# A gated cross-attention and 8-bit FFN block: order of products and value products changed, start-up transfers on two queues, last entries' FFN steps regrouped

**Profile.** How to read it: one execution, slowest core, us unless ns; L and a number is a source line. 1 busy time by engine, 2 the same in 40 slices (tenths; PEclk the granted TensorE clock), 3 DMA queues, 4 the chain that set the end, 5 groups by cost and what they waited for, 6 DMA issues and landing times.

```text
span 250.9 us, 4099 instructions
## 1 busy us (share of the span) xinstructions
PE 164.7 (66%) x1403; PEld 73.3 (29%) x1403; DVE 148.3 (59%) x336; ACT 119.0 (47%) x168; POOL 101.4 (40%) x190
## 2 busy tenths in 40 slices
PE   2533558849678578775769878756975759773513
PEld 1300232314342322342325233422341315251311
DVE  5529817746786656858693547675677562526130
ACT  2330027978378845534566434453455555631301
POOL 4489625514155802613289023502250260445340
PEclk9999995797999977979995558995699997967575
DMA  5555696980006341000525210000000000000000
GB/s 164 106 167 110 178 258 182 252 168 0 5 13 76 93 123 44 3 3 1 65 45 150 66 44 21 3 3 3 21 5 1 5 25 3 21 0 21 0 22 21
DMA packets 18936, 15.61 MB, mean 62 GB/s; under 512 B 2226, under 2 KB 18628, under 8 KB 18916
## 3 DMA queue, kind: packets, MB, share of 16 engines
q1 hardware_dynamic: 17472, 14.63, 24.2%
q10 hardware_dynamic: 1444, 0.72, 1.0%
HBM read 5.65 MB, written 1.05 MB: 27 GB/s over the span
## 4 chain that ended last, share of the span: by engine, by line
PE 32%; DVE 29%; SPq 13%; issue 10%; DMA 5%; ACT 4%; POOL 4%; POOLq 1%; ACTq 0%; DVEq 0%
DVE nmx L769 15%; SPq L260 8%; PE ps_exp L973 5%; PE ps_max L965 5%; PE ps_max L1043 4%; PE ps_max L1061 4%; DMA rows<-negm 4%; PE ps_max L1005 4%; PE ps_pv L994 3%; DVE hs L831 3%; DVE hb L826 3%; PE ps_exp L1051 2%; DVE x_sb L838 1%; DMA probs<-in_mask_Bx1x_fk 1%; ACT probs L611 1%
## 5 line engine op out<-in xcount | busy, mean ns | idle before, releaser
L769 DVE TENSOR_REDUCE nmx<-ps_max 128x2 f32<-128x512 f32 x128 | 82.2, 685 | 63.7 <-PE ps_max L965 63.7
L611 ACT ACTIVATE probs<-ps_exp 128x1024 f32<-128x1024 f32 x64 | 64.8, 1015 | 43.7 <-PE ps_exp L973 43.5
L994 PE MATMUL ps_pv<-probs,v_aug 128*32 128x256 f32 x512 | 46.9, 443 | 7.0 <-ACT yT L645 3.2
L965 PE MATMUL ps_max<-rows 64*128 64x256 bf16 x256 | 30.2, 320 | 15.7 <-DVE nmx L769 7.3
L973 PE MATMUL ps_exp<-rows 64*128 64x256 bf16 x256 | 28.9, 310 | 6.7 <-DMA rows<-negm 5.7
L353 POOL TENSOR_SCALAR rstd<-mv 128x1 f32<-128x1 f32 (+1 forms) x13 | 3.2, 244 | 64.4 <-DVE mv L817 50.5
L965 PEld LDWEIGHTS ps_max<-rows 64*128 64x128 bf16 x256 | 12.5, 106 | 26.4 <-DVE nmx L769 9.6
L1043 PE MATMUL ps_max<-w1T,yT 128*128 128x512 bf16 x32 | 13.4, 518 | 10.0 <-DVE x_sb L812 5.2
L600 ACT ACTIVATE negm<-ps_pv 32x256 bf16<-32x256 bf16 x16 | 5.9, 369 | 29.1 <-PE ps_pv L1025 29.1
L826 DVE SCALAR_TENSOR_TENSOR hb<-hb,ps_max 128x512 f32<-128x512 f32 x16 | 10.9, 678 | 13.9 <-ACT hb L653 13.9
L994 PEld LDWEIGHTS ps_pv<-probs,v_aug 128*32 128x32 f32 x512 | 11.1, 115 | 24.4 <-issue 17.0
(11 more groups left out here) (125 smaller groups left out, 240.4 us busy)
## 6 DMA issues: line engine op xcount, KB each, us to landing
rows<-parts SPq DMA_DIRECT2D x36, 128.0 KB, 2.4
w_nat<-in_L_ffn_W SPq DMA_DIRECT2D x8, 256.0 KB, 4.9
rows<-parts SPq DMA_DIRECT2D x21, 64.0 KB, 2.1
out<-x_sb SPq DMA_DIRECT2D x8, 128.0 KB, 1.7
mask_b<-in_mask_Bx1x_fk SPq DMA_DIRECT2D x1, 768.0 KB, 4.8
rows<-aug_m SPq DMA_DIRECT2D x6, 128.0 KB, 5.0
rows<-aug_s SPq DMA_DIRECT2D x6, 128.0 KB, 4.8
x_sb<-in_x SPq DMA_DIRECT2D x1, 512.0 KB, 5.3
```

The lines of the kernel that those rows point to most:

```text
L611: nc.scalar.activation(probs[:, s % PROBS, :], ps_exp[:, exp_at[("exp", s)] % 2, :], ACT.Exp).then_inc(S["exp_done"], 1)
L769: nc.vector.tensor_reduce(nmx[:, b % 2, :, u // UQ * U + hh * UQ + u % UQ], ps_max[:, at % VEC, :].rearrange("t (c s) -> t c s", c=DC), AX ...
L965: ins = nc.tensor.matmul(bank[:, c * T:(c + 1) * T], at_rows(0, b, h)[:, c * 128:(c + 1) * 128], at_rows(1, b, h), start=True, stop=True)
L994: ins = nc.tensor.matmul(ps_pv[32 * j:32 * j + 32, 0:T], v_aug[:, b // 2 % 2, v0:v0 + 32], probs[:, g % PROBS, o:o + T], start=(half == 0 ...
```

**Timings so far.**

- median of 3 runs: 251.2 us (250.31 to 253.68)
- time of the profiled execution: 253.48 us
- its span in the profile: 250.9 us
- PE busy (TensorE matmul): 164.7 us (66%)
- DVE busy (VectorE): 148.3 us (59%)
- ACT busy (ScalarE): 119.0 us (47%)
- POOL busy (GpSimd): 101.4 us (40%)
- chain that ended last, by engine: PE 32%; DVE 29%; SPq 13%; issue 10%; DMA 5%
- mean DMA rate: 62 GB/s

**Task.**

```python
# cross-attention, 16 heads of 8 channels, T = S = 256
q = Wq @ layernorm(x) + bq ; k = Wk @ ctx + bk ; v = Wv @ ctx + bv
dot  = einsum('bhdt,bhds->bhts', q, k) / sqrt(8)
dot  = mask * dot - (1 - mask) * 1e6
att  = einsum('bhts,bhds->bhdt', softmax(dot, -1) * mask, v)
x = x + tanh(g_xattn) * att
# FFN, D = 256, FF = 1024, both weights ternary, both inputs rounded to 8 bits by row
def bitlinear(a, w):
    s  = 127 / clip(max|a| per row, 1e-5);  aq = clip(round(a * s), -128, 127) / s
    m  = 1 / clip(mean|w|, 1e-5);           wq = clip(round(w * m), -1, 1) / m
    return aq @ wq.T
x = x + tanh(g_ffn) * bitlinear(silu(bitlinear(layernorm(x), W1)), W2)
```

**Modification.**

- TensorE's order in a slot: exponential's scores, scores for the maxima, then (new) all products on the `ps_max` banks (w_total, v, att, back, up, down), then the value products (`attend`), then the rest. Before, `attend` came ahead of all of them. VectorE and GpSimd take their per-entry steps from att on one slot sooner, in most cases the slot in which TensorE makes the product.
- Start: the first entry's rows are issued by SyncE (parts of k, mask rows) and ScalarE (parts of q) side by side; the first shift is issued by ScalarE's queue; the FFN weights are loaded in slots 3 to 10 in place of slots -7 to 0, and their sums, rounding and turning come later; `v_aug` is cleared by VectorE in place of GpSimd, before the first maxima; the row statistics of the next pair come two slots later.
- End: entries 5, 6 and 7 have their own tables with FFN steps in earlier slots. Entries 6 and 7 have y normalised and rounded by VectorE; entry 7 also has h rounded by VectorE, in two halves of 512 columns, turned and copied in two halves. GpSimd keeps the inverse deviation.

The diff, cut where only names or table look-ups change:

```diff
@@ -151,22 +151,44 @@
 
         PE_ENTRY = {"shift0": -3, "shift1": 1, "att": 10, "back": 12, "y_turn": 17, "up0": 19, "up1": 21,
                     "h_turn": 27, "down": 30}
-        DVE_ENTRY = {"nm0": 3 - AHEAD, "nm1": 7 - AHEAD, "att": 11, "back": 13, "y_max": 15, "silu0": 20, "silu1": 22,
-                     "h_max0": 23, "h_max1": 24, "down": 31}
-        POOL_ENTRY = {"y": 13, "y_quant": 15, "h_quant": 24}
+        DVE_ENTRY = {"nm0": 3 - AHEAD, "nm1": 7 - AHEAD, "att": 10, "back": 12, "y_max": 14, "silu0": 19, "silu1": 21,
+                     "h_max0": 22, "h_max1": 23, "down": 30}
+        POOL_ENTRY = {"y": 12, "y_quant": 14, "h_quant": 23}
+
+
+        PE_LATE = {B - 3: {"up1": 20, "h_turn": 23, "down": 24},
+                   B - 2: {"back": 11, "y_turn": 13, "up0": 14, "up1": 15, "h_turn": 18, "down": 20},
+                   B - 1: {"back": 11, "y_turn": 13, "up0": 14, "up1": 14, "h_turn": 16, "down": 17}}
+        DVE_LATE = {B - 3: {"silu1": 20, "h_max0": 20, "h_max1": 21, "down": 24},
+                    B - 2: {"back": 11, "y": 11, "y_max": 11, "y_quant": 11, "silu0": 14, "silu1": 15, "h_max0": 15, "h_max1": 16,
+                            "down": 20},
+                    B - 1: {"back": 11, "y": 11, "y_max": 11, "y_quant": 11, "silu0": 14, "silu1": 14, "h_max0": 15, "h_max1": 15,
+                            "h_quant": 15, "down": 17}}
+        POOL_LATE = {B - 3: {"h_quant": 21}, B - 2: {"rstd": 11, "h_quant": 16}, B - 1: {"rstd": 11}}
+        Y_ON_DVE, H_ON_DVE = (B - 2, B - 1), (B - 1,)
+
+        STEPS = ("shift0", "shift1", "nm0", "nm1", "att", "back", "rstd", "y", "y_max", "y_quant", "y_turn", "up0", "up1", "silu0", "silu1",
+                 "h_max0", "h_max1", "h_quant", "h_turn", "down")
+
+        def by_entry(table, late):
+            steps = [{**table, **late.get(b, {})} for b in range(B)]
+            return [{w: at[w] for w in STEPS if w in at} for at in steps]
+
+        PE_AT, DVE_AT, POOL_AT = by_entry(PE_ENTRY, PE_LATE), by_entry(DVE_ENTRY, DVE_LATE), by_entry(POOL_ENTRY, POOL_LATE)
         PE_PAIR = {"k": -10, "q": -9}
-        DVE_PAIR = {"stats": -14}
+        DVE_PAIR = {"stats": -12}
         ACT_PAIR = {"k": -10, "q": -9, "hi_k": -9, "hi_q": -8, "mid_k": -8, "mid_q": -7}
-        POOL_PAIR = {"xn": -14, "mask_k": -10, "mask_q": -9, "rest_k": -9, "rest_q": -8, "low_k": -8, "low_q": -7}
+        POOL_PAIR = {"xn": -12, "mask_k": -10, "mask_q": -9, "rest_k": -9, "rest_q": -8, "low_k": -8, "low_q": -7}
         ROWS_AT = -8
-        V_PE, V_DVE = -7, -6
-        W_AT = {"w_sum1": 1, "w_sum2": 3, "w_total": 5, "w_round1": 7, "w_round2": 8, "w_clip1": 8, "w_clip2": 9,
-                "w_turn1": 12, "w_turn2": 14}
-        W_DVE = {"w_total": 6}
-        LAST = U * (B - 1) + 32
+        V_AT = -7
+        X_REST_AT, WEIGHTS_AT = 1, 3
+        W_AT = {"w_sum1": 8, "w_sum2": 12, "w_total": 13, "w_round1": 14, "w_round2": 15, "w_clip1": 15, "w_clip2": 16,
+                "w_turn1": 17, "w_turn2": 20}
+        W_DVE = {"w_total": 13}
+        LAST = U * (B - 1) + 18
 
         def of_entry(table, s):
-            return [(w, b) for b in range(B) for w, at in table.items() if s == U * b + at]
+            return [(w, b) for b in range(B) for w, at in table[b].items() if s == U * b + at]
 
         def of_pair(table, s):
             return [(w, p) for p in range(1, PAIRS) for w, at in table.items() if s == max(2 * U * p - AHEAD + at, 1 - AHEAD)]
...
@@ -174,20 +196,20 @@
         def of_weights(s, table=W_AT):
             return [(w, 0) for w, at in table.items() if s == at]
 
-        def of_v(at, first, s):
-            return [("v", p) for p in range(PAIRS) if s == (2 * U * p + at if p else first)]
+        def of_v(s):
+            return [("v", p) for p in range(PAIRS) if s == (2 * U * p + V_AT if p else -1)]
 
         def pe_events(s):
-            return of_weights(s) + of_pair(PE_PAIR, s) + of_v(V_PE, -1, s) + of_entry(PE_ENTRY, s)
+            return of_weights(s) + of_pair(PE_PAIR, s) + of_v(s) + of_entry(PE_AT, s)
 
         def dve_events(s):
-            return of_entry(DVE_ENTRY, s) + of_weights(s, W_DVE) + of_v(V_DVE, 0, s) + of_pair(DVE_PAIR, s)
+            return of_entry(DVE_AT, s) + of_weights(s, W_DVE) + of_v(s) + of_pair(DVE_PAIR, s)
 
         def act_events(s):
-            return of_weights(s) + of_entry(PE_ENTRY, s) + of_pair(ACT_PAIR, s)
+            return of_weights(s) + of_entry(PE_AT, s) + of_pair(ACT_PAIR, s)
 
         def pool_events(s):
-            return of_weights(s) + of_entry(POOL_ENTRY, s) + of_v(V_DVE, 0, s) + of_pair(POOL_PAIR, s)
+            return of_weights(s) + of_entry(POOL_AT, s) + of_v(s) + of_pair(POOL_PAIR, s)
 
 
         MIX = ("h_turn",)
...
@@ -261,12 +283,11 @@
 
 
             first = slice(0, T)
+            sp.wait_ge(S["first_hi"], 1)
+            part_to_rows(sp, 1, 0, 0, first, S["entry0_rows"])
             sp.wait_ge(S["aug_set0"], 2)
             sp.wait_ge(S["dve_consts"], 2)
             aug_to_rows(0, first, S["entry0_rows"])
-            for o in (1, 0):
-                sp.wait_ge(S["first_hi"], 2 - o)
-                part_to_rows(sp, o, 0, 0, first, S["entry0_rows"])
             sp.wait_ge(S["first_mid"], 1)
             part_to_rows(sp, 1, 0, 1, first, S["entry0_rows"])
             sp.wait_ge(S["first_low"], 1)
...
@@ -305,8 +326,8 @@
                 sp.dma_start(dst, negm[:, half, :]).then_inc(S["shift_in"], 16)
 
             for s in range(-AHEAD, LAST):
-                for what, b in of_entry(PE_ENTRY, s):
-                    if what in ("shift0", "shift1"):
+                for what, b in of_entry(PE_AT, s):
+                    if what in ("shift0", "shift1") and (what, b) != ("shift0", 0):
                         send_shift(b, int(what[-1]))
                 for p in range(1, PAIRS):
                     at = s - (2 * U * p - AHEAD + ROWS_AT)
...
@@ -318,12 +339,13 @@
                         aug_to_rows(p, slice(0, 2 * T), aug_rows[p])
                     if 0 <= at < 2 * PARTS:
                         pair_part(p, at)
-                if s + AHEAD < 2 * PIECES:
-                    load_weights(s + AHEAD)
-                if s + AHEAD == 2 * PIECES:
+                if 0 <= s - WEIGHTS_AT < 2 * PIECES:
+                    load_weights(s - WEIGHTS_AT)
+                if s == X_REST_AT:
                     sp.dma_start(x_sb[:, 4:B, :], x[4:B].rearrange("b c t -> c b t")).then_inc(S["ld_x_rest"], 16)
+                if s == X_REST_AT + 1:
                     sp.dma_start(c_sb[:, 4:B, :], ctx_in[4:B].rearrange("b c t -> c b t")).then_inc(ld_c[4], 16)
-                for what, b in of_entry(DVE_ENTRY, s):
+                for what, b in of_entry(DVE_AT, s):
                     if what == "down":
                         sp.wait_ge(S["vec_out"], vec_end[("down", b)] + 1)
                         sp.dma_start(out[b], x_sb[:, b, :]).then_inc(S["stored"], 16)
...
@@ -419,11 +441,6 @@
             v = sel[:, U * HD:O_COLS].rearrange("p (i j) -> p i j", i=2)
             nc.gpsimd.affine_select(out=v, in_=v, compare_op=ALU.not_equal, fill=1.0, base=-HD,
                                     pattern=[[-16, 2], [-32, 4]], channel_multiplier=1).then_inc(S["consts"], 1)
-            for i in range(2):
-                link(nc.gpsimd.memset(v_aug[:, i], 0.0))
-                ins = nc.gpsimd.memset(v_aug[:, i, 16:16 + V_LEN].rearrange("s (n d) -> s n d", d=VH)[:, :, HD:HD + 1], 1.0)
-                ins.then_inc(S["v_clear"], 1)
-
             def pair_normalise(p):
                 pool.wait_ge(S["ln_stats"], p + 2)
                 if p == 1:
...
@@ -495,11 +512,14 @@
                         qk_low("qk".index(what[-1]), i)
                     if what == "v":
                         mask_v(i)
-                    if what == "y":
+                    if what == "y" and i not in Y_ON_DVE:
                         normalise_y(i)
-                    if what == "y_quant":
+                    if what == "rstd":
+                        pool.wait_ge(S["ln2_stats"], i + 1)
+                        inverse_std(mv2[:, 1:2], rstd2[:], minus_half[:, 0:1]).then_inc(S["rstd2_ready"], 1)
+                    if what == "y_quant" and i not in Y_ON_DVE:
                         quantise_y(i)
-                    if what == "h_quant":
+                    if what == "h_quant" and i not in H_ON_DVE:
                         quantise_h(i)
                     if what in ("w_clip1", "w_clip2"):
                         clip_weights(int(what[-1]) - 1)
...
@@ -526,7 +546,7 @@
             first_part(1, 1)
             first_part(0, 1)
 
-            for k, done in ((1, "first_mid"), (2, "first_low")):
+            for k, done in enumerate(("first_hi", "first_mid", "first_low")):
                 act.wait_ge(S[done], 2)
                 for g, by in enumerate(SEGMENTS):
                     if by[0] == k:
...
@@ -595,10 +615,15 @@
```

(121 more changed lines are left out.)

**Estimate beforehand.** No engine was taken to bound the kernel by itself; three stretches were summed: 251.2 - 6 (start) + 1 (later shift) - 3 (middle) - 8 (end) = 235 us, 8 in 10 between 228 and 242.

**After the run.** Faster: a run takes 6.4% less time than it did.

The changed kernel takes 236.2 us (median of 4 runs, 234.6 to 237.2) against 252.3 us for the kernel before on the same chip; the ratio is 0.936 with a 95% interval of 0.927 to 0.946. The profiled execution took 235.7 us, its span is 233.8 us.

A forecast was written before the change was run, and what follows sets the result against it.

The forecast's parts named there:

- 6 us at the start: Start: sooner first shift (about 3 us), shorter cast and sooner first rows together give about 6 us, all on the path.
- 1 us given back there: Start: weights now load beside row transfers in slots 3 to 10, making a later shift cost 1 us.
- 3 us in the middle: Middle: VectorE gets its input sooner with other products ahead of the value products, 3 us in all.
- 8 us at the end: End: a shorter chain for entry 7, less the cost of work moved in front, nets 8 us.
- 0.5 us an entry: Middle: input 0.6 to 1 us sooner some five times per entry, only partly on the path; 0.5 us taken.
- The rival of the prediction: VectorE stalls 0.6 us at six products of each of eight entries: 29 us more, about 265 us; slower 0.03.
- The cast beside the memset: Start: the 1.75 us cast beside GpSimd's memset of v_aug should shrink to the usual 0.2 us.
- sooner by two queues: Start: the first rows, issued by two queues, come about 1 us sooner.
- entry 7's chain alone: End: summed from its steps' durations, entry 7's chain needs about 20 us from its gathering, against 30 now.
- the work of entries 5 and 6 moved in front: End: work of entries 5 and 6 placed ahead of entry 7's chain costs about 2 us.

**Why the prediction was right in its time and wrong in its sum.**

The forecast was 235 us, as 6 us at the start, 1 us given back there, 3 us in the middle and 8 us at the end, and the kernel takes 236.2 us. The three parts behind it were badly sized and made up for each other; that the total came out is luck. Stretches are told below by the product att, TensorE's gathering of an entry's heads, which stands at a fixed slot of each entry.

**Main cause.** VectorE takes each product from att on one slot sooner, in most cases the slot in which TensorE makes it. With that alone the old kernel took 231.4 us (ratio 0.921, 0.911 to 0.932), at least the whole gain of the change. (GpSimd's steps, v and the weights' total moved in the same run; TensorE's waits for GpSimd's rounded y and h stayed, 13.6 and 13.8 us.) Three banks go round between TensorE and VectorE; a product left a slot longer holds the bank that TensorE's next product needs, and both engines take their lists in order, so TensorE waits (1.76 us at one att before) and VectorE after it (2.09 us). TensorE's waits for banks that VectorE still had to empty of such products fell from 20.1 us to 3.6 with the slots alone. VectorE's idle time ahead of the row maxima fell from 63.7 to 19.0 us with the slots alone, to 21.5 us in the kernel after. The Trainium skill, Perfetto Trace Analysis, section Matmuls, says that products should rotate through banks so that the evacuation of one overlaps the next; this trace agrees in that the two engines overlap, and shows that rotation alone, which the kernel before had, was not enough here: the order in which the consumer empties the banks made the difference.

**The middle, forecast 3 us by the wrong half.** The prediction said that VectorE gets its input 0.6 to 1 us sooner because the other products go ahead of the value products, and took 0.5 us an entry. That step failed twice. The stretch between the gatherings of entries 1 and 6 shrank by 12.8 us where 3 were forecast, and the place of the value products is not what did it. Moved alone in the old kernel it made it 11% slower (280.8 us, with TensorE's bank waits at 40.2 us); beside the sooner slots it made no difference in the old kernel (232.0 us with it, 231.4 without); and put back in the new kernel it changed the span from 233.8 to 234.1 us and this stretch from 110.1 to 108.1 us (median time 239.8 us, ratio 0.930 to 0.974, so a few us elsewhere are not excluded). The value products had been useful filler in front of a bank wait. The prediction looked at when a product is made, and not at when its bank comes free.

**The rival of the prediction.** It feared that VectorE, taking products in the slot of their making, would stall 0.6 us at each, 29 us in all. With the slots alone it does wait longer for att's products (16.5 us against 7.2), at its part of silu (21.0 against 13.9) and for v (4.2 us), but saves 44.7 us ahead of the maxima (63.7 - 19.0). The stalls are real and smaller than what they free.

**The start, forecast 5 us net.** The cast beside the memset shrank as said (1.75 to 0.17 us) and the first exponential's scores came at 31.41 instead of 36.23 us, 4.8 us where 6 were forecast: the first rows did not come sooner by two queues (first maximum's scores at 17.0 us, 16.8 before). The prediction took all of this to be on the path, and most of it is not. Compared with the old kernel with the new order alone (232.0 us), the new one with all weight work in its old slots (229.7 us) makes its first scores 4.5 us sooner, but its gathering of entry 0 only 1.1 us sooner. The 1 us given back for a later shift was the mis-sized term for what the late weights cost. TensorE stood 8.4 us for one shift transfer, and the weights' sums, rounding and turning, moved into busier slots, cost about 4.5 us between the gatherings of entries 1 and 2. With loads and weight work all put back to their old slots the new kernel took 229.7 us (ratio 0.910, 0.905 to 0.915). So this part of the change costs about 6.4 us (236.18 - 229.74). That the loads are the reason for the 8.4 us is only half true: with only the loads put back the wait broke up into others and slots 0 to 10 took 28.2 us instead of 27.7, with the DMA engines 97% busy.

**The end, forecast 8 us.** The prediction added up entry 7's chain alone, about 20 us, and that was right: 21.0 us from its gathering to the end, against 30.4 before. It allowed 2 us for the work of entries 5 and 6 moved in front, and that term failed: the stretch before grew by 9.6 us. Against the same kernel with the old end, TensorE is busy 4.7 us more there and idle 4.4 us more. The largest single piece of the idle time is a wait of 3.59 us for entry 6's y, which is gathered, added, normalised, rounded and turned within four slots and stands in TensorE's order ahead of the next exponentials. With the old end put back the new kernel took 237.2 us, with the same span (233.6 against 233.8 us); with all weight work in its old slots the new end took 43.8 us from entry 6's gathering, and the old kernel with the new order alone, old end, 43.8 us too. In the kernel with the old order the new end did give 4.8 us (39.2 against 44.0 us from entry 6's gathering), seen in one trace each; why it gives nothing in the new order was not tested.

**What stays open.** TensorE's busy time, for the same products, moved along with the spans (164.7 us before, 152.8 with the slots alone, 175.8 with the place alone) and so did its mean granted clock (0.838, 0.889, 0.774). How much of the gain is fewer waits and how much is the clock that comes with them no run here separates.

**What to carry to other kernels.**

Where a few banks go round between two in-order engines, look at when the consumer frees each bank, not only at when the producer fills it: empty a product before the next slot's regular work, above all if a later product needs its bank. Independent work belongs in front of a wait, as filler: moved behind the waits it cost 11% here, and once the waits were gone its place made no difference. A serial chain pulled forward for a shorter tail must not stand in the order ahead of the work that still fills the engines, and a load moved off one wait has to be checked against the DMA share of the slots that it is moved into.

**What the hardware showed that was not expected.**

- A change of order that puts the same products behind waits lowered the mean granted clock of TensorE from 0.838 to 0.774 and raised the value products from 443 to 489 ns; the order that took waits away raised it to 0.889 and brought them to 421 ns. In these traces, one of each kernel, waits cost TensorE twice: the wait itself, and slower matmuls.
- A VectorE cast of 128 x 16 values took 1.75 us beside a GpSimd memset and ended within 0.03 us of it, and 0.17 us without one. The cast two steps ahead of it took 0.68 us beside another memset and ended with that one too, against 0.19 us without. The Trainium skill, SBUF — State Buffer, section Who interferes with whom, has a reason that fits: a VectorE cast can use the ports that it shares with GpSimd, and whichever comes first blocks the other. The trace agrees.
- A shift transfer of 16 KB that landed in the time of full DMA engines let TensorE's scores start 4.9 to 7.0 us after its issue; in the kernel before it was 3.9 us at slot 8, with the DMA engines 76% busy from 50 to 57 us.
